# Start of a gated attention kernel: loads on two queues, the first batch in two halves, and an order of its own for the first three steps

### What is the reference?

```python
xn = layernorm(x)                                  # over the 128 features, eps 1e-5
q = xn @ QK                                        # 128x128
attn = softmax(q @ xn^T / sqrt(128))               # 512x512 for each batch
s = (attn @ xn) @ VO
gate, up = xn @ wg^T, xn @ wu^T                    # int weights / 127, 128 -> 384
g = silu((silu(gate) * up) @ wd^T)                 # 384 -> 128, then silu
out = x + s * g
```

### What does the change do?

The loads go on two queues, SyncE's and ScalarE's, in the order of first use; x of batch 0 is loaded as two halves, one on each queue, and each weight has a semaphore of its own. Batch 0 goes from its statistics to its q product in two halves of 256 rows, which are turned into two different PSUM banks (front_ps and ffn_ps) and projected into the two banks of probsT_ps. The variance plus eps of batch 0 moves from GpSimd to VectorE. The steps -1, 0 and 1 leave the step function, and each engine has a written list of parts for them; the loop and the last steps stay. The halves of the copies on VectorE, which mirror those on ScalarE, and the rest of the lists of ScalarE and VectorE are left out below.

```diff
@@ -127,6 +130,17 @@
         tanh_f_done, gT_done, sgT_done = sem("tanh_f_done"), sem("gT_done"), sem("sgT_done")
         back_done, scaled_done, final_done = sem("back_done"), sem("scaled_done"), sem("final_done")
         last_done = sem("last_done")
+        x0_half_loaded = sem("x0_half_loaded")
+        stats_half_done, aggr_half_done = sem("stats_half_done"), sem("aggr_half_done")
+        var_eps_half_done, rstd_half_done = sem("var_eps_half_done"), sem("rstd_half_done")
+        xn_half_ready, xT_half_done = sem("xn_half_ready"), sem("xT_half_done")
+        xT_hi_half_ready, xT_lo_half_ready = sem("xT_hi_half_ready"), sem("xT_lo_half_ready")
+        q_half_done, q_hi_half_ready, q_lo_half_ready = (
+            sem("q_half_done"), sem("q_hi_half_ready"), sem("q_lo_half_ready"))
+        HALF = T // 2
+        xT0_ps = [front_ps, ffn_ps]
+        q0_ps = probsT_ps
+        halves = [slice(h * HALF, (h + 1) * HALF) for h in range(2)]

         def live(b):

...
@@ -139,8 +153,6 @@
         def run_steps(eng, step):


-            for b in range(-1, 2):
-                step(b, b // 2, b % 2)
             with eng.Fori(1, PAIRS - 1) as pair:
                 for p in range(2):
                     step(pair * 2 + p, pair, p)
...
@@ -152,13 +164,10 @@

         @block.sync
         def _(sp):
-            sp.dma_start(x_all[:, 0, :], x_v[0]).then_inc(x_loaded[0], 16)
-            sp.dma_start(qk_f[:, :], qk).then_inc(vo_qk_loaded, 16)
-            sp.dma_start(vo_f[:, :], vo).then_inc(vo_qk_loaded, 16)
-            sp.dma_start(wg_i[:, :], w_gate_t).then_inc(ffn_w_loaded, 16)
-            sp.dma_start(wu_i[:, :], w_up_t).then_inc(ffn_w_loaded, 16)
-            sp.dma_start(wd_i[:, :], w_down_t.rearrange("(j p) d -> p j d", p=P)).then_inc(ffn_w_loaded, 16)
+            sp.dma_start(x_all[:, 0, :HALF], x_v[0, :, :HALF]).then_inc(x0_half_loaded, 16)
+            sp.dma_start(wg_i[:, :], w_gate_t).then_inc(wg_loaded, 16)
             sp.dma_start(x_all[:, 1, :], x_v[1]).then_inc(x_loaded[1], 16)
+            sp.dma_start(vo_f[:, :], vo).then_inc(vo_loaded, 16)
...
                 pool.wait_ge(aggr_done, n + 1)
+                pool.wait_ge(rstd_done, n)
                 nc.gpsimd.tensor_tensor(var_eps[:, :], mean_var[:, p, :, 1], eps[:, :], ALU.add).then_inc(var_eps_done, 1)

+            def inverse_deviation_half(half):
+                pool.wait_ge((var_eps_half_done, var_eps_done)[half], 1)
+                s = slice(2 * half, 2 * half + 2)
+                nc.gpsimd.tensor_tensor(rstd[:, s], var_eps[:, s], minus_half[:, s],
+                                        ALU.pow).then_inc((rstd_half_done, rstd_done)[half], 1)
+
             def inverse_deviation(n):
+                if not later(n, 2):
+                    pool.wait_ge(xn_ready, n)
                 pool.wait_ge(var_eps_done, n + 1)
                 nc.gpsimd.tensor_tensor(rstd[:, :], var_eps[:, :], minus_half[:, :], ALU.pow).then_inc(rstd_done, 1)

-            def layernorm(n, p):
-
-                variance_plus_eps(n, p)
+            def centre(n, p):
+                pool.wait_ge(aggr_done, n + 1)
+                if later(n, 2):
+                    pool.wait_ge(xn_ready, n)
                 x_b = x_all[:, n, :].rearrange("p (i d) -> p i d", i=TILES)
                 nc.gpsimd.tensor_tensor(xc[:, :, :], x_b, mean_var[:, p, :, 0:1].to_broadcast([P, TILES, D]),
                                         ALU.subtract).then_inc(xc_done, 1)
-                inverse_deviation(n)
+
+            def normalise(n, p):
                 pool.wait_ge(xc_done, n)
                 pool.wait_ge(rstd_done, n + 1)
                 nc.gpsimd.tensor_tensor(xn[p][:, :, :], xc[:, :, :], rstd[:, :].unsqueeze(2).to_broadcast([P, TILES, D]),
                                         ALU.mult).then_inc(xn_ready, 1)
+
+            def layernorm(n, p):
+                variance_plus_eps(n, p)
+                centre(n, p)
+                inverse_deviation(n)
+                normalise(n, p)

             def xv_hi_part(b, p):
...
-            variance_plus_eps(0, 0)
-            inverse_deviation(0)
-            layernorm(1, 1)
-
...
+            inverse_deviation_half(0)
+            inverse_deviation_half(1)
+            variance_plus_eps(1, 1)
+            inverse_deviation(1)
+            centre(1, 1)
+            normalise(1, 1)
+            xv_hi_part(0, 0)
+            xv_lo_part(0, 0)
+            h_part(0, 0, 0)
+            h_part(0, 0, 1)
+            h_part(0, 0, 2)
+            centre(2, 0)
+            variance_plus_eps(2, 0)
+            inverse_deviation(2)
+            xv_hi_part(1, 1)
+            normalise(2, 0)
+            h_part(1, 1, 0)
...
+                else:
...
+            def turn_x_half(half):
+                pe.wait_ge((xn_half_ready, xn_ready)[half], 1)
+                for k in range(TILES // 2):
+                    last = nc.tensor.transpose(xT0_ps[half][:, k * P:(k + 1) * P], xn[0][:, 2 * half + k, :], ident[:, :])
+                last.then_inc((xT_half_done, xT_done)[half], 1)
+
+            def project_q_half(half):
+                pe.wait_ge((xT_lo_half_ready, xT_lo_ready)[half], 1)
+                pe.wait_ge(qk_lo_ready, 1)
+                s = halves[half]
+                product(q0_ps[half][:, :HALF], [(qk_hi[:, :], xT_hi[0][:, s]), (qk_hi[:, :], xT_lo[0][:, s]),
+                                                (qk_lo[:, :], xT_hi[0][:, s])]).then_inc((q_half_done, q_done)[half], 1)
+
             def project_q(n, p):
                 pe.wait_ge(xT_lo_ready, n + 1)
-                if not later(n, 1):
-                    pe.wait_ge(w_lo_ready, 2)
                 product(front_ps[:, :], [(qk_hi[:, :], xT_hi[p][:, :]), (qk_hi[:, :], xT_lo[p][:, :]),
                                          (qk_lo[:, :], xT_hi[p][:, :])]).then_inc(q_done, 1)
...
             def scores(b, p, i):
-                pe.wait_ge(q_lo_ready, b + 1)
+                if later(b, 1) or i >= 2:
+                    pe.wait_ge(q_lo_ready, b + 1)
+                else:
+                    pe.wait_ge(xT_lo_ready, 1)
+                    pe.wait_ge(q_lo_half_ready, 1)
...
+            turn_x_half(0)
+            turn_x_half(1)
+            project_q_half(0)
+            gate_up(0, 0, 0)
+            scores(0, 0, 0)
+            project_q_half(1)
+            scores(0, 0, 1)
+            gate_up(0, 0, 1)
+            turn_x(1, 1)
+            scores(0, 0, 2)
+            turn_probs(0, 0)
+            scores(0, 0, 3)
+            gate_up(0, 0, 2)
+            down(0, 0, 0)
+            turn_probs(0, 1)
+            project_q(1, 1)
+            down(0, 0, 1)
+            gate_up(1, 1, 0)
+            turn_probs(0, 2)
+            scores(1, 1, 1)
+            turn_probs(0, 3)
+            scores(1, 1, 0)
+            down(0, 0, 2)
+            gate_up(1, 1, 1)
+            attend(0, 0, 0)
+            attend(0, 0, 1)
+            attend(0, 0, 2)
+            attend(0, 0, 3)
+            gate_up(1, 1, 2)
+            scores(1, 1, 2)
+            turn_x(2, 0)
+            turn_probs(1, 0)
+            scores(1, 1, 3)
+            turn_probs(1, 1)
+            project_q(2, 0)
+            turn_probs(1, 2)
+            project_vo(0)
+            gate_up(2, 0, 0)
+            turn_probs(1, 3)
+            scores(2, 0, 0)
+            turn_back(0)
+            scores(2, 0, 1)
+            attend(1, 1, 0)
+            gate_up(2, 0, 1)
+            attend(1, 1, 1)
+            attend(1, 1, 2)
             run_steps(pe, step)


         @block.scalar
         def _(act):
+            act.dma_start(x_all[:, 0, HALF:], x_v[0, :, HALF:]).then_inc(x_loaded[0], 16)
+            act.dma_start(qk_f[:, :], qk).then_inc(qk_loaded, 16)
+            act.dma_start(wu_i[:, :], w_up_t).then_inc(wu_loaded, 16)
+            act.dma_start(wd_i[:, :], w_down_t.rearrange("(j p) d -> p j d", p=P)).then_inc(wd_loaded, 16)
+
...
-            act.wait_ge(vo_qk_loaded, 2 * 16)
-            nc.scalar.activation(qk_hi[:, :], qk_f[:, :], ACT.Copy).then_inc(w_hi_ready, 1)
-            nc.scalar.activation(vo_hi[:, :], vo_f[:, :], ACT.Copy).then_inc(w_hi_ready, 1)
-            act.wait_ge(ffn_w_loaded, 3 * 16)
-            nc.scalar.activation(wg[:, :], wg_i[:, :], ACT.Copy).then_inc(w_hi_ready, 1)
-            nc.scalar.activation(wu[:, :], wu_i[:, :], ACT.Copy).then_inc(w_hi_ready, 1)
-            nc.scalar.activation(wd[:, :, :], wd_i[:, :].rearrange("p (j d) -> p j d", j=HT), ACT.Copy).then_inc(w_hi_ready, 1)
+            def xT_part_half(half):
+                act.wait_ge((xT_half_done, xT_done)[half], 1)
+                nc.scalar.activation(xT_hi[0][:, halves[half]], xT0_ps[half][:, :HALF],
+                                     ACT.Copy).then_inc((xT_hi_half_ready, xT_hi_ready)[half], 1)
+
+            def q_part_half(half):
+                act.wait_ge((q_half_done, q_done)[half], 1)
+                nc.scalar.activation(q_hi[0][:, halves[half]], q0_ps[half][:, :HALF], ACT.Copy,
```

(213 more changed lines are left out.)

### Where does the old version spend its time?

One profiled execution on the slowest core, in us unless ns is written; L12 is line 12 of the kernel. 1 busy time (PEld: TensorE's weight loads), 2 busy tenths in 40 slices (PEclk: granted clock), 3 DMA queues, 4 the chain that ended last, 5 costly groups with the idle time before them and its releaser, 6 DMA issues.

```text
span 243.1 us, 4070 instructions
## 1 busy us (share of the span) xinstructions
PE 225.0 (93%) x1152; PEld 183.4 (75%) x1152; DVE 210.4 (87%) x458; ACT 183.0 (75%) x418; POOL 165.6 (68%) x166
## 2 busy tenths in 40 slices
PE   0578999999999999999999999999999999999873
PEld 0447788888888888888888888888888888888651
DVE  2568999898989989898989989898999989897832
ACT  2438686978979696987979696987979696997830
POOL 3515594958688695958689595858779595855540
PEclk9999999999999999999999999999999999999996
DMA  6600000000301012010301012010401010011011
GB/s 175 202 0 0 0 4 0 18 29 1 129 0 43 0 50 79 0 43 0 129 0 43 0 46 83 0 43 0 129 0 43 0 43 0 0 46 44 0 43 43
DMA packets 5735, 9.19 MB, mean 38 GB/s; under 512 B 608, under 2 KB 1760, under 8 KB 5728
## 3 DMA queue, kind: packets, MB, share of 16 engines
q1 hardware_dynamic: 5728, 9.11, 11.1%
HBM read 4.92 MB, written 4.19 MB: 37 GB/s over the span
## 4 chain that ended last, share of the span: by engine, by line
PE 90%; DVE 5%; ACT 1%; DMA 1%; issue 1%; POOL 1%; DVEq 0%
PE front_ps L268 23%; PE score_ps L268 18%; PE ffn_ps L268 13%; PE probsT_ps L304 11%; PE gate_ps L268 9%; PE up_ps L268 9%; PE ffn_ps L355 3%; PE front_ps L276 3%; DMA x_all<-in_x 1%; DVE act_g L545 1%; DVE sgT L561 1%; DVE neg_max L539 1%; DVE xT_lo L516 1%; DVE gT L556 1%; DVE h L552 1%
## 5 line engine op out<-in xcount | busy, mean ns | idle before, releaser
L233 POOL TENSOR_TENSOR h_lo<-h,h_hi 128x512 fp32r<-128x512 f32 x48 | 61.2, 1290 | 49.8 <-ACT h_hi L419 49.8
L539 DVE TENSOR_REDUCE neg_max<-score_ps 128x1 f32<-128x512 f32 x64 | 43.4, 681 | 4.2 <-PE score_ps L268 4.2
L434 ACT ACTIVATE probs<-score_ps,neg_max 128x512 f32<-128x512 f32 x64 | 44.4, 707 | 0.0
L534 DVE TENSOR_TENSOR probsT_lo<-probsT_ps,probsT_hi 128x512 fp32r<-128x512 f32 x64 | 43.7, 683 | 0.0
L445 ACT ACTIVATE tanh_g<-gate_ps 128x512 f32<-128x512 f32 x48 | 29.0, 604 | 16.8 <-PE up_ps L268 16.8
L304 PE MATMUL probsT_ps<-ident,probs 128*128 128x128 f32 x256 | 38.3, 273 | 1.4 <-ACT probs L434 1.4
L439 ACT ACTIVATE probsT_hi<-probsT_ps 128x512 fp32r<-128x512 f32 x64 | 38.8, 606 | 0.1
L304 PEld LDWEIGHTS probsT_ps<-ident,probs 128*128 128x128 f32 x256 | 31.2, 141 | 8.4 <-ACT probs L434 2.0
L545 DVE SCALAR_TENSOR_TENSOR act_g<-tanh_g,gate_ps 128x512 f32<-128x512 f32 x48 | 32.8, 684 | 3.5 <-ACT tanh_g L445 3.0
L429 ACT ACTIVATE scaled<-ffn_ps,recip 128x128 f32<-128x128 f32 x60 | 17.1, 370 | 24.4 <-PE ffn_ps L355 24.4
L552 DVE TENSOR_TENSOR h<-up_ps,act_g 128x512 f32<-128x512 f32 x48 | 32.9, 686 | 0.6
(11 more groups left out here) (69 smaller groups left out, 510.3 us busy)
## 6 DMA issues: line engine op xcount, KB each, us to landing
x_all<-in_x SPq DMA_DIRECT2D x16, 256.0 KB, 2.7
out_dram<-x_all SPq DMA_DIRECT2D x15, 256.0 KB, 2.0
out_dram<-x_all SPq DMA_DIRECT2D x2, 128.0 KB, 1.7
wg_i<-in_w_gate_t SPq DMA_DIRECT2D x1, 192.0 KB, 3.1
wu_i<-in_w_up_t SPq DMA_DIRECT2D x1, 192.0 KB, 3.2
wd_i<-in_w_down_t SPq DMA_DIRECT2D x1, 192.0 KB, 3.6
qk_f<-in_qk SPq DMA_DIRECT2D x1, 64.0 KB, 2.4
vo_f<-in_vo SPq DMA_DIRECT2D x1, 64.0 KB, 3.3
```

What stands on the lines that cost most here:

```text
L233: nc.gpsimd.tensor_tensor(h_lo[p][j][:, :], h[j][:, :], h_hi[p][j][:, :].bitcast(F32), ALU.subtract).then_inc(h_lo_ready[j], 1)
L434: nc.scalar.activation(probs[i][:, :], score_ps[i % 2][:, :], ACT.Exp, bias=neg_max[p][:, i:i + 1], accum_out=row_sum[p][:, i:i + 1]).then ...
L534: nc.vector.tensor_tensor(probsT_lo[p][:, :, s], probsT_ps[i % 2][:, :].rearrange("p (k t) -> p k t", k=TILES), probsT_hi[p][:, :, s].bitc ...
L539: nc.vector.tensor_reduce(neg_max[p][:, i:i + 1], score_ps[i % 2][:, :], AX.X, ALU.max, negate=True).then_inc(max_done[i], 1)
```

### How fast was the old version?

| | before |
|---|---|
| time, median of 3 | 245.78 us (245.11 to 245.93) |
| profiled execution: span | 243.1 us |
| TensorE busy | 225.0 us (93%) |
| VectorE busy | 210.4 us (87%) |
| ScalarE busy | 183.0 us (75%) |
| GpSimd busy | 165.6 us (68%) |
| chain that ended last | PE 90%, DVE 5%, ACT 1%, DMA 1%, POOL 1% |

### Did it help?

Run time went down by 1.8%.

| | before | after |
|---|---|---|
| time, median | 245.44 us (245.09 to 245.93) | 241.04 us (240.70 to 241.37) |
| ratio after / before, 95% interval | | 0.9822 (0.9805 to 0.9839) |
| profiled execution: span | 243.1 us | 238.7 us |
| TensorE busy | 225.0 us | 225.5 us |
| VectorE busy | 210.4 us | 210.4 us |

The kernel is 4.4 us faster, and the spans differ by the same 4.4 us. The busy times of TensorE and VectorE have hardly changed, so the time came out of TensorE's waits.

The account below looks back on a forecast made before the run. Past the first 25 us TensorE was taken as the bound. With 3.2 us from the head and 1.2 us from 15 to 25 us, 245.8 - 4.4 = 241.4 us was forecast, range 239.2 to 243.8 us.

Parts of the forecast that it names:

- the first term: Head of the kernel, where TensorE waits for the first batch: overlapping halves were to save 3.2 us.
- the second: From 15 to 25 us: the new order was to win about half of TensorE's idle time, 1.2 us.
- Past the first 25 us TensorE is the bound.: After 25 us: waits run through TensorE's instructions almost without a gap, its work and rate untouched; no size given.
- The second half of the normalised x 0.5 us earlier.: Head: statistics and normalisation shrink to half pieces, two powers of about 1.03 us in series; about 0.5 us earlier.
- Turn and copies 1.1 us shorter.: Head: turn and copies in halves, in two banks, take about 1.1 us off 2.5 us before the q product.
- The q product (1.65 us) out of the way of gate and up.: Head: its first half fits into the wait for the second half, its second half comes later; 1.65 us.
- Half of TensorE's 2.44 us of idle time at 15 to 25 us, 1.2 us.: From 15 to 25 us: new order wins about half of 1.79 + 0.65 us idle, VectorE being 94% busy from 20.
- The adverse case: VectorE's wait for QK's split, four ScalarE loads ahead, and a bad join with the loop: 247 us; slower 0.04.

### Why was the prediction right?

The forecast was 241.4 us: 4.4 us off 245.8 us, with 3.2 us from the head (the first 15 us) and 1.2 us from the stretch at 15 to 25 us. Measured were 241.04 us, 4.4 us below 245.44 us. The mechanism was right, but that the total was met so closely is partly luck: the first term was too large by 0.4 us and the second too small by more. The main cause is that TensorE waits less in the first 25 us: with batch 0 taken in halves it reaches its big products earlier, and with the new order of the first three steps it no longer waits between them. The halves give 2.7 us (with loads and halves but the old order the kernel takes 242.82 us, where the kernel before took 245.48 us beside it), the order the other 1.8 us (242.82 to 241.04), and the loads on two queues nothing (alone: ratio 1.0004, 0.9988 to 1.002; with the rest of the change but one queue: 241.09 us).

- **"Past the first 25 us TensorE is the bound."** Held. From 40 to 200 us TensorE is idle in neither kernel, and at the start of its last turn, near the end, the kernel after is 4.1 us ahead (234.71 against 238.85 us). The other 0.3 us between the two spans is that last turn, which ran with a granted clock of 0.62 in the trace before and of 1.00 in the one after (0.95 and 0.66 us).
- **The second half of the normalised x 0.5 us earlier.** It is ready at 6.72 instead of 7.30 us, 0.58 us earlier. The two powers on GpSimd were taken as 1.03 us each, which was too much: with two numbers a row instead of four they took 0.72 and 0.74 us. But the second could start only at 5.35 us, behind VectorE's work for the second half.
- **Turn and copies 1.1 us shorter.** From the normalised x to the last split of the turned x it was 2.6 us (7.30 to 9.90) and is 1.6 us (6.72 to 8.34), 1.0 us shorter. The separate PSUM banks matter for it: with both halves in one bank, and the wait that this needs, the second turn began at 7.57 instead of 6.78 us and the kernel took 242.08 instead of 241.04 us.
- **The q product (1.65 us) out of the way of gate and up.** Gate started 1.50 us behind the split of the turned x before and starts 0.10 us behind it now, so 1.4 us; the first matmuls of gate overlapped the last of q. In all gate and up are done at 10.49 instead of 13.32 us: 2.8 us, where 3.2 were forecast. How the 2.8 us divide among these steps is read from the two traces; by a run of its own only the one bank was tried.
- **Half of TensorE's 2.44 us of idle time at 15 to 25 us, 1.2 us.** Too small. All of it went (0.02 us left), and the order is worth 1.8 us by the runs (1.5 us by the traces). Before, TensorE turned probs (the exponentials of the scores) directly behind gate and up and waited 1.4 us for the exponential. Now the turn of batch 1's x and a score product stand in between, and the split of the turned x has more TensorE work ahead of the q product that needs it. The step that was off is the reading of VectorE's 94% busy share as a limit: VectorE stays 91 to 96% busy from 15 to 25 us after, and TensorE is not idle.
- **Why the terms still met the total.** 2.7 + 2.4 us of idle time went, but a new 0.15 us wait and more TensorE busy time were given back: 0.5 us over the span, and 0.8 us without the last turn, which was 0.3 us shorter. Where the 0.8 us comes from is open.
- **The adverse case, VectorE stalled behind QK's split and four loads issued by ScalarE.** It did not come: qk_lo, the low part of QK, is made at 4.93 us, and the normalisation of the first half starts at 5.18 us, 0.03 us behind the end of its power (5.15 us). On the chain that ended last qk_lo takes 0.17 us.

The loads changed nothing for two reasons that the traces show. The first half of x lands at 3.36 us, hardly earlier than the whole x at 3.46 us before. And what the queues deliver afterwards is not what the first products wait for: wu and wd took 5.9 us from issue to landing, against 3.2 and 3.6 us before, and still came in time. The Trainium skill (DMA: Bandwidth & Descriptors, Issuing engines are not separate DMA queues) says that issuing from several engines saves only the issue time, as the same DMA engines do the work. This case agrees, with the ratio of 1.0004 for the loads alone. What the order of the loads does move is batch 1: on one queue, issued last, its x landed at 8.27 us, and GpSimd's chain for it then ended last ahead of the first down product, which took back the 0.3 us by which the first turn came earlier (that product starts at 17.11 us, with two queues at 17.18 us).

That chain on GpSimd is also what a new order can trip over. With the same lists but batch 0 whole, the aggregation of batch 1 stood behind the split of q on VectorE, GpSimd stood idle for 7.16 us, TensorE waited 0.5 us for what GpSimd made, the first down product came at 20.88 us, and the kernel took 244.86 us. With that aggregation moved up the waits for GpSimd were gone, the product came at 20.50 us, and the kernel took 243.81 us; the intervals of the two overlap, so the size of this gain is not shown.

### What carries over to other kernels?

In a pipeline whose steady state keeps one engine full, price a change of the head by the idle time of that engine up to where it becomes full, and check that this idle time is not just moved. Cutting the first tile in halves paid here, where a serial chain of four engines stands before the first big product, and a separate PSUM bank for each half was worth 1.0 us of it. A busy share near 95% on a second engine does not say that the waits for it must stay, since what TensorE does between asking and needing can be reordered. But each reordering has to be followed on the third engine too, here GpSimd, whose work for the next batch hangs on one early instruction of VectorE.

### What did the runs show of the hardware?

TensorE begins at its lower level (1.2 GHz) although the windows show a granted clock of 1.00 there, and rises to the upper one (2.4 GHz) after that. Starts of 512 columns are 0.43 us apart at the lower level and 0.23 to 0.24 us at the upper one. TensorE after the change, with one bank, with the old order, and with the new loads alone, around the rise (start us, length us):

```profile
11.14 0.56 PE L307 MATMUL score_ps<-xT_hi,q_lo 128*128 128x512 f32 x1
...
12.37 0.40 PE L307 MATMUL score_ps<-xT_hi,q_lo 128*128 128x512 f32 x1
```

```profile
13.40 0.55 PE L307 MATMUL score_ps<-xT_lo,q_hi 128*128 128x512 f32 x1
13.78 0.40 PE L307 MATMUL score_ps<-xT_hi,q_lo 128*128 128x512 f32 x1
```

```profile
12.25 0.44 PE L295 MATMUL score_ps<-xT_hi,q_hi 128*128 128x512 f32 x1
12.53 0.39 PE L295 MATMUL score_ps<-xT_lo,q_hi 128*128 128x512 f32 x1
```

```profile
15.51 0.63 PE L295 MATMUL score_ps<-xT_hi,q_lo 128*128 128x512 f32 x1
...
16.34 0.40 PE L295 MATMUL gate_ps<-xT_lo,wg 128*128 128x512 f32 x1
```

The rise came near 11.5 us after the change, near 13.6 us with one bank, where TensorE had idled 1.02 and 0.34 us on the way, and near 13.6 us before. With one bank the scores of the first two tiles and the half q product between them took 2.93 us (11.25 to 14.18) against 2.28 us (10.49 to 12.77), so in that trace the late rise cost about 0.65 us beside the 0.76 us of the waits. That the waits made the rise late is not shown. The kernel before and the one with the new loads alone run the same products in the same order there, start at 7.45 and 7.65 us and both wait 1.41 us on the way, yet one rose near 13.6 us and the other near 16 us. With the old order, which starts at 5.97 us and waits no more than 0.2 us on the way, the rise came near 12.3 us, 0.8 us later than after the change. So single traces of such kernels can differ by some tenths of a microsecond through the rise alone, and part of the 1.5 us that the traces give for the new order is this: the same products took 2.62 us with the old order (10.53 to 13.15) against 2.28 us.

At the end of the kernel the level can fall again. Before its last turn TensorE waits 1.50 and 0.8 us in both kernels; that turn took 0.95 us with a granted clock of 0.62 in the trace before and 0.66 us with 1.00 in the one after.

The power on GpSimd took 0.72 us for two numbers a row and 1.03 us for four, which by an estimate from these two makes some 0.4 us that do not scale with the numbers.
